# Row halves, four maxima banks and two score banks in three attention cores

## The diff under test

Each unit's q and k tiles hold two heads one above the other, at rows 0 and 64, and two beside each other. A product covers the 48 rows of its half (50 with the maxima), and neighbouring steps alternate between the halves. One k tile serves both products, the values are read where they were computed (no copy), and only the rows of the constant -1 are set ahead. Both kinds of core use banks 0 to 3 for the maxima products and 4 and 5 for the scores (before: 2 and 4 in the causal cores, 4 and 2 in the other). Without a mask one VectorE instruction reduces two banks at once; with a mask VectorE adds the mask and takes the maximum in one instruction that writes back to the bank, and the mask product is gone. Maxima are taken in the order of query blocks. TensorE takes two score products, then two maxima products. The loops over sequences are written out.

```diff
-MAX_ROW = 64
+HALF_ROWS = 64
+MAX_ROW = TERM_ROWS
...
+        self.banks = ctx.enter_context(nc.psum_tensor("banks", [P, 8, 512], F32))
...
+def load_group(eng, b, g, qk_scr, staging, staged):
+
+    q_st, k_st = staging
+    tokens = slice(b * SEQ, (b + 1) * SEQ)
+    q_rows, k_rows = (scr.rearrange("j (d h) t -> (j d) h t", h=HEADS) for scr in qk_scr)
+    for r in range(2):
+        heads, rows = slice(GROUP * g + 2 * r, GROUP * g + 2 * r + 2), slice(HALF_ROWS * r, HALF_ROWS * r + TERM_ROWS)
+        eng.dma_start(q_st[g][rows, :, :], q_rows[:, heads, tokens]).then_inc(staged[g], 16)
+        eng.dma_start(k_st[g][rows, :, :], k_rows[:, heads, tokens]).then_inc(staged[g], 16)
...
+            if mask is not None:
+                nc.vector.memset(mask[:, 0:SEQ - P], 0.0)
+                nc.vector.tensor_copy(mask[:, SEQ - P:SEQ], w["mask"][:, :])
...
-    q_st = [st.sb(f"q_st{s}", [P, GROUP, SEQ], BF16) for s in range(SLOTS)]
-    kM_st = [st.sb(f"kM_st{s}", [P, GROUP, SEQ], BF16) for s in range(SLOTS)]
-    kE_st = [st.sb(f"kE_st{s}", [P, GROUP, SEQ], BF16) for s in range(SLOTS)]
-    v_st = [st.sb(f"v_st{s}", [P, TPS, GROUP, 32]) for s in range(SLOTS)]
...
+    q_st, k_st = ([st.sb(f"{n}{s}", [P, 2, SEQ], BF16) for s in range(SLOTS)] for n in ("q_st", "k_st"))
...
+            for tile in k_st:
+                for r in range(2):
+                    nc.vector.memset(tile[HALF_ROWS * r + 32:HALF_ROWS * (r + 1), :, :], -1.0)
+    return q_st, k_st
...
     STEPS = GROUP * TPS
-    E_BANKS, M_BANKS = (4, 2) if causal else (2, 4)
-    FIRST_BANKS = 4
-    T_STEP = 3
-    e_bank, m_bank, o_bank, t_bank = env.bank[0:E_BANKS], env.bank[E_BANKS:E_BANKS + M_BANKS], env.bank[6], env.bank[7]
+    UNITS = BATCH * GROUPS
+    E_RING, M_RING = 2, 4
+    m_bank, e_bank, o_bank, t_bank = env.bank[0:4], env.bank[4:6], env.bank[6], env.bank[7]
...
+    def half(r):
+        return slice(HALF_ROWS * r, HALF_ROWS * r + TERM_ROWS)
+
+    def with_max(r):
+        return slice(HALF_ROWS * r, HALF_ROWS * r + TERM_ROWS + M_PARTS)
+
+    def m_step(s):
+        qt, j, r = s // GROUP, s % GROUP // 2, s % 2
+        return qt, j, r, 2 * TPS * r + TPS * j + qt
+
+    def e_step(s):
+        kt, j, r = s // GROUP, s % GROUP // 2, s % 2
+        return kt, j, r, 2 * r + j
+
+    def pe_m(pe, i, s):
+        (qt, j, r, _), g, n = m_step(s), i % GROUPS, STEPS * i + s
         if s == 0:
-            pe.wait_ge(staged[g], 64 * (b + 1))
-
-        if not first:
-            pe.wait_ge(max_done, (GROUPS * b + g) * STEPS + s + 1 - M_BANKS + MAX0)
-        elif STEPS * g + s >= FIRST_BANKS:
-            pe.wait_ge(max_done, g * STEPS + s + 1 - FIRST_BANKS + MAX0)
-        out = first_bank(g, s) if first else m_bank[s % M_BANKS]
-        mm = nc.tensor.matmul(out[:, 0:keys_to(qt)], q_st[g][:, h, qt * P:(qt + 1) * P], kM_st[g][:, h, 0:keys_to(qt)],
-                              start=True, stop=not causal)
-        if causal:
-            mm = nc.tensor.matmul(out[:, qt * P:(qt + 1) * P], identb[:, :], mask[:, :], start=False, stop=True)
-        mm.then_inc(m_ready, 1)
-
-    def pe_t(pe, b, g, first=False):
-        i = GROUPS * b + g
-        pe.wait_ge(max_done, MAX0 + STEPS * i + STEPS)
-        if not first:
+            pe.wait_ge(staged[g], 64 * (i // GROUPS + 1))
+        if n >= M_RING:
+            pe.wait_ge(max_done, n + 1 - M_RING if causal else n // 2 + 1 - M_RING // 2)
+        nc.tensor.matmul(m_bank[n % M_RING][:, 0:keys_to(qt)], q_st[g][half(r), j, qt * P:(qt + 1) * P], k_st[g][half(r), j, 0:keys_to(qt)],
+                         start=True, stop=True).then_inc(m_ready, 1)
+
+    def pe_t(pe, i):
+        pe.wait_ge(max_done, STEPS * (i + 1) if causal else STEPS // 2 * (i + 1))
+        if i:
             pe.wait_ge(m_split, i)
-        nc.tensor.transpose(t_bank[0:STEPS, 0:P], rowmax[g % 2][:, :], env.ident[:, :]).then_inc(turned, 1)
-
-    def pe_e(pe, b, g, s):
-        kt, h = divmod(s, GROUP)
+        nc.tensor.transpose(t_bank[0:STEPS, 0:P], rowmax[i % 2][:, :], env.ident[:, :]).then_inc(turned, 1)
+
...
+        (kt, j, r, _), g, n = e_step(s), i % GROUPS, STEPS * i + s
...
+            pe.wait_ge(m_rows[g], 32 * M_PARTS * (i // GROUPS + 1))
+        if n >= E_RING:
+            pe.wait_ge(exp_done, n + 1 - E_RING)
+        nc.tensor.matmul(e_bank[n % E_RING][:, q_from(kt):SEQ], k_st[g][with_max(r), j, kt * P:(kt + 1) * P],
+                         q_st[g][with_max(r), j, q_from(kt):SEQ], start=True, stop=True).then_inc(e_ready, 1)
...
         for h in range(GROUP):
-            mm = nc.tensor.matmul(o_bank[32 * h:32 * (h + 1), q_from(kt):SEQ], v_st[g][:, kt, h, :],
+            mm = nc.tensor.matmul(o_bank[32 * h:32 * (h + 1), q_from(kt):SEQ], v_pad[:, TPS * b + kt, GROUP * g + h, :],
                                   probs[:, kt, h, q_from(kt):SEQ], start=kt == 0, stop=kt == TPS - 1)
...
+    def pe_unit(pe, i):
+        for s in range(0, STEPS, 2):
+            for k in range(2):
+                pe_e(pe, i, s + k)
+            if i + 2 < UNITS:
+                for k in range(2):
+                    pe_m(pe, i + 2, s + k)
+            if s == 0 and i + 1 < UNITS:
+                pe_t(pe, i + 1)
+            if s == GROUP - 2 and i:
+                pe_v(pe, i - 1, TPS - 1)
+            if s % GROUP == GROUP - 2 and s >= GROUP:
+                pe_v(pe, i, s // GROUP - 1)
+
+    def dve_max(dve, i, s):
+        (qt, j, r, col), n = m_step(s), STEPS * i + s
+        if causal:
+            dve.wait_ge(m_ready, n + 1)
+            src, out = m_bank[n % M_RING][:, 0:keys_to(qt)], rowmax[i % 2][:, col:col + 1]
+            nc.vector.tensor_tensor_reduce(out=src, in0=src, in1=mask[:, SEQ - keys_to(qt):SEQ], scale=1.0,
+                                           scalar=-3.0e38, op0=ALU.add, op1=ALU.max, accum_out=out).then_inc(max_done, 1)
+        elif r:
+            dve.wait_ge(m_ready, n + 1)
+            pair = n % M_RING - 1
+            nc.vector.tensor_reduce(rowmax[i % 2][:, col - 2 * TPS:col + 1:2 * TPS], env.banks[:, pair:pair + 2, :], AX.X,
+                                    ALU.max).then_inc(max_done, 1)
+
...
-        i = GROUPS * b + g
+            if i + 2 < UNITS:
+                dve_max(dve, i + 2, s)
+            if s == 2 and i + 1 < UNITS:
+                dve_split(dve, i + 1)
...
+    def sp_maxima(sp, i):
+        g = i % GROUPS
...
-            row = q_st[g][MAX_ROW + j:MAX_ROW + j + 1, :, :].rearrange("p h (t q) -> p (h t) q", q=P)
-            sp.dma_start(row, m_part[g % 2][:, j, :]).then_inc(m_rows[g], 16)
...
+            for r in range(2):
+                row = q_st[g][HALF_ROWS * r + MAX_ROW + j:HALF_ROWS * r + MAX_ROW + j + 1, :, :].rearrange("p h (t q) -> p (h t) q", q=P)
+                sp.dma_start(row, m_part[i % 2][2 * TPS * r:2 * TPS * (r + 1), j, :]).then_inc(m_rows[g], 16)
```

More of the change, by code:

```diff
@@ L51, in __init__ @@
         self.ident = sb("ident", [P, P])
-        self.bank = [ctx.enter_context(nc.psum_tensor(f"bank{i}", [P, 512], F32)) for i in range(8)]
+        self.banks = ctx.enter_context(nc.psum_tensor("banks", [P, 8, 512], F32))
+        self.bank = [self.banks[:, i, :] for i in range(8)]
 class Stage:
@@ L225, in all_sent, with attention8_prep @@
         eng.wait_ge(sem, 16 * len(TERM_RUNS[0]) * len(range(i, units, len(sent))))
[L228 to L239, removed]
+def load_group(eng, b, g, qk_scr, staging, staged):
[6 more added lines that the diff above has]
+        eng.dma_start(k_st[g][rows, :, :], k_rows[:, heads, tokens]).then_inc(staged[g], 16)
+def attention8_prep(env, st, cfg, qk_scr, v_pad, staging, staged, part, sent, mask):
     nc, tag = env.nc, cfg["tag"]
@@ L244, in attention8_prep @@
     weights = dict(cfg["weights"])
-    if consts:
+    if mask is not None:
         weights["mask"] = "causal_mask"
@@ L280, in _ @@
                         sp.wait_ge(sent[i], 16 * len(TERM_RUNS[0]))
-                    sp.wait_ge(v_kept, 1)
                 if u > 2 and u % 2:
-                    load_group(sp, 0, u // 2 - 1, qk_scr, v_pad, staging, staged)
+                    load_group(sp, 0, u // 2 - 1, qk_scr, staging, staged)
             if not cfg["send_late"]:
@@ L433, in _, with attention8_core @@
         def _(dve):
[L434 to L448, removed]
+            for tile in k_st:
+                for r in range(2):
+                    nc.vector.memset(tile[HALF_ROWS * r + 32:HALF_ROWS * (r + 1), :, :], -1.0)
+    return q_st, k_st
+def attention8_core(env, st, cfg, qk_scr, v_pad, o_raw, staging, staged, sent, mask):
     nc, causal = env.nc, cfg["causal"]
     scale = 1.0 / math.sqrt(DH)
-    q_st, kM_st, kE_st, v_st = staging
+    q_st, k_st = staging
     STEPS = GROUP * TPS
-    E_BANKS, M_BANKS = (4, 2) if causal else (2, 4)
-    FIRST_BANKS = 4
-    T_STEP = 3
-    e_bank, m_bank, o_bank, t_bank = env.bank[0:E_BANKS], env.bank[E_BANKS:E_BANKS + M_BANKS], env.bank[6], env.bank[7]
+    UNITS = BATCH * GROUPS
+    E_RING, M_RING = 2, 4
```

(155 more changed lines are left out.)

1 line of the change is left out of this document (removed).

## What the kernel has to compute

```python
# l1a
logits = jnp.einsum('bhqd,bhkd->bhqk', q, k) * scale
logits = logits + (1.0 - mask)[None, None, :, :] * big_neg
attn = jax.nn.softmax(logits, axis=-1)
out = jnp.einsum('bhqk,bhkd->bhqd', attn, v)
...
# l1f
attn = jnp.einsum('bhqd,bhkd->bhqk', q, k) / np.sqrt(DH).astype(np.float32)
attn = jax.nn.softmax(attn, axis=-1)
sa = jnp.einsum('bhqk,bhkd->bhqd', attn, v)
...
# l2a
scores = jnp.einsum('bhtd,bsd->bhts', q, k) / jnp.sqrt(jnp.float32(D))
scores = jnp.where(mask[None, None], scores, -jnp.inf)
probs = jax.nn.softmax(scores, axis=-1)
attn = jnp.einsum('bhts,bsd->bhtd', probs, v)
```

## Where the time went without the edit

| | before |
|---|---|
| median of 3 runs | 2485.5 us (2482.68 to 2486.5) |
| the profiled execution: time, span | 2485.18 us, 2482.9 us |
| busy share PE, DVE, ACT, POOL | 79%, 72%, 41%, 36% |
| mean granted TensorE clock | 0.858 of full speed |
| scores of l1a, first to last start | 807.2 to 960.9 us |
| scores of l1f, first to last start | 1122.6 to 1320.6 us |
| scores of l2a, first to last start | 1562.9 to 1716.4 us |

### Profiler output for the unedited kernel

The page is one execution under the profiler, slowest core; times in us unless marked ns, Lnnn a source line. Parts: engine busy times, 40 slices in busy tenths (PEclk is TensorE's granted clock), DMA queues, the critical chain, the costliest instruction groups (busy, mean ns, idle before and its releaser), DMA issues. The chain is left out here.

```text
span 2482.9 us, 31666 instructions
## 1 busy us (share of the span) xinstructions
PE 1950.1 (79%) x8554; PEld 960.9 (39%) x8554; DVE 1794.4 (72%) x3275; ACT 1009.8 (41%) x1957; POOL 882.1 (36%) x835
## 2 busy tenths in 40 slices
PE   4988988898464996759996884896865888848997
PEld 2433433343252443522223432342641233236775
DVE  4788888886555773278873485784266999969998
ACT  1333433343232663016772101564035666524553
POOL 3566766665111231120000013232001666633443
PEclk8999999999586997579998897998586898858998
DMA  2000000000006450153330006452002000020000
GB/s 84 3 5 5 5 2 5 5 5 1 26 1 159 73 94 13 53 151 62 62 49 10 0 1 167 75 88 33 4 16 51 1 0 0 0 86 1 0 0 18
DMA packets 108078, 87.77 MB, mean 35 GB/s; under 512 B 21446, under 2 KB 102508, under 8 KB 107340
## 3 DMA queue, kind: packets, MB, share of 16 engines
q1 hardware_dynamic: 107404, 86.41, 15.9%
q10 hardware_dynamic: 576, 0.20, 0.0%
HBM read 47.32 MB, written 19.92 MB: 27 GB/s over the span
## 5 line engine op out<-in xcount | busy, mean ns | idle before, releaser
L503 PE MATMUL bank<-stg_kM_st,stg_q_st 128*128 128x512 bf16 (+3 forms) x768 | 255.9, 343 | 67.2 <-PEq L265 55.2
L2182 ACT ACTIVATE l0a_core_probs<-bank 128x512 f32<-128x512 f32 x256 | 152.1, 598 | 324.6 <-PE bank L2095 318.8
L521 PE MATMUL bank<-stg_q_st,stg_kE_st 128*128 128x512 bf16 (+3 forms) x768 | 243.9, 334 | 18.8 <-ACT l1f_core_probs L584 4.9
L1497 POOL TENSOR_TENSOR l3scan_hc<-l3scan_state,l3scan_c_sb 128x512 f32<-128x512 f32 x128 | 162.1, 1269 | 82.1 <-DVE l3scan_state L1479 72.8
L555 DVE TENSOR_REDUCE l1f_core_rowmax<-bank 128x1 f32<-128x512 f32 x256 | 158.7, 680 | 35.8 <-PE bank L503 35.3
L2022 DVE TENSOR_REDUCE l0a_core_rowmax<-bank 128x1 f32<-128x512 f32 x256 | 168.9, 665 | 18.6 <-PE bank L2002 17.1
L1437 PE MATMUL bank<-l3scan_hc,ident 128*128 128x512 f32 x256 | 153.0, 689 | 30.1 <-DVE l3m_zs L1489 21.0
L584 ACT ACTIVATE l1f_core_probs<-bank 128x512 f32<-128x512 f32 x256 | 139.2, 598 | 80.0 <-PE bank L521 80.0
L2212 POOL TENSOR_TENSOR l0a_core_total<-l0a_core_total,l0a_core_probs 128x1024 f32<-128x1024 f32 x64 | 155.0, 2422 | 8.6 <-ACT l0a_core_probs L2182 1.6
L2002 PE MATMUL bank<-l0a_core_k_hi,l0a_core_q_split 128*128 128x512 f32 x256 | 149.8, 594 | 8.2 <-DVE l0a_core_rowmax L2022 5.1
L1479 DVE TENSOR_TENSOR_SCAN l3scan_state<-l3scan_decay,bank 128x512 f32<-128x512 f32 x128 | 153.9, 1208 | 1.5 <-ACT l3scan_decay L1459 1.5
(11 more groups left out here) (509 smaller groups left out, 4538.5 us busy)
## 6 DMA issues: line engine op xcount, KB each, us to landing
l3g_w<-in_l3f_w SPq DMA_DIRECT2D x18, 256.0 KB, 5.6
stg_v_st<-l1a_v_v_pad SPq DMA_DIRECT2D x16, 256.0 KB, 5.1
stg_v_st<-l1f_v_v_pad SPq DMA_DIRECT2D x16, 256.0 KB, 5.0
stg_v_st<-l2a_v_v_pad SPq DMA_DIRECT2D x16, 256.0 KB, 4.9
stg_q_st<-l1a_q_scr SPq DMA_DIRECT2D x16, 192.0 KB, 3.4
stg_kM_st<-l1a_k_scr SPq DMA_DIRECT2D x16, 192.0 KB, 4.3
stg_kE_st<-l1a_k_scr SPq DMA_DIRECT2D x16, 192.0 KB, 4.9
stg_q_st<-l1f_q_scr SPq DMA_DIRECT2D x16, 192.0 KB, 3.5
```

The lines of the kernel that those rows point to most:

```text
L503: mm = nc.tensor.matmul(out[:, 0:keys_to(qt)], q_st[g][:, h, qt * P:(qt + 1) * P], kM_st[g][:, h, 0:keys_to(qt)], start=True, stop=not causal)
L521: nc.tensor.matmul(e_bank[s % E_BANKS][:, q_from(kt):SEQ], kE_st[g][:, h, kt * P:(kt + 1) * P], q_st[g][:, h, q_from(kt):SEQ], start=True, ...
L1497: nc.gpsimd.tensor_tensor(hc[n % HC_RING][:, :], state[n % RING][:, :], c_sb[n % RING][:, :], ALU.mult).then_inc(hc_done, 1)
L2182: nc.scalar.activation(probs[p % 2][:, kt, h, :], e_bank[(p + s + (s >= SUM_AT)) % 2][:, :], ACT.Exp, scale=scale).then_inc(exp_done, 1)
```

## A guess before measuring

It saw TensorE 95% busy in masked units and 98% in unmasked ones, where ScalarE idles behind a value product. Zeroing -6, loads -9, unmasked core -8, masked cores +16 sum to -7 us: 2478 us, range 2442 to 2515.

## Measured

Run time went up by 3.9%.

| | before | after |
|---|---|---|
| median | 2485.7 us (4 runs) | 2581.0 us (4 runs, 2578.68 to 2583.87) |
| ratio | 1 | 1.0386, 95% interval 1.0368 to 1.0404 |
| the profiled execution: span | 2482.9 us | 2581.2 us |
| busy share PE, DVE, ACT, POOL | 79%, 72%, 41%, 36% | 78%, 70%, 39%, 33% |
| mean granted TensorE clock | 0.858 | 0.776 |

The account below looks back on a forecast made before the run.

Parts of the forecast that it names:

- a lower granted clock, once TensorE is less busy, would be worse; it is 1.00 in both cores now: Masked and unmasked cores: a clock loss named as worse than the 2500 us rival, given no size or chance of its own.
- The accumulator adds 0.08 us and VectorE's last four maxima hold up the transpose: Masked cores: accumulator adds 0.08 us per maximum; VectorE goes from 7.6 to 8.9 us per unit; next unit's transpose waits.
- The strongest rival named: Masked cores: accumulator costs 0.15 us or more, VectorE sets 10.8 us per unit, +38 us, 2500 us; slower overall 0.40.
- the 10.1 forecast: Masked cores: expected 10.1 us per unit in place of 9.6, over 32 units.
- Two score banks cost: Masked cores: score banks fall from four to two, part of the +16 us there together with VectorE's maxima.
- the term of +16 us for the masked cores: Masked cores: 10.1 us per unit in place of 9.6 over 32 units, from fewer score banks and VectorE's accumulator maxima.
- Two heads in different rows should run together, and the unmasked core gains 8 us: Unmasked core: paired heads overlap in TensorE, the hole shrinks about 0.1 us in 3.1: -6 us, and -2 before first score.
- Zeroing gives 6 us, the loads 9, and 2 more ahead of the unmasked core: Ahead of the cores: smaller memsets -6 us, two of four copies dropped -9 us, before the unmasked core's first score -2.
- the 3 us of its loads: Preparation of each core: two of four copies go, shortening ScalarE's 5.16 us wait for stores; 3 us per core taken.

## Review

### Why the prediction was wrong

The forecast was 2478 us, a gain of 7 us; measured were 2581.0 us, a loss of 95.

**The main cause.** The maxima and score products now cover 48 or 50 of TensorE's 128 rows, and with them TensorE was granted 0.51 of its full clock in the two masked (causal) cores, the lower of its two levels (1.2 GHz), where it was granted 1.00 (2.4 GHz) before. With products over all 128 rows put back, and the banks, the order of products and VectorE's instructions of the change kept, the clock was 1.00 again and the kernel took 2497.8 us: 83 of the 95 us. The two masked cores, 156.3 and 156.1 us before, took 204.9 and 205.2 us with the change and 159.5 and 158.4 us with full rows. With half of the rows and the two products of a pair one after the other, the clock stayed at 0.50, so it is the rows that lose it and not the overlap.

**The step that failed: "a lower granted clock, once TensorE is less busy, would be worse; it is 1.00 in both cores now".** The forecast named the clock, tied it to the busy share, and gave it neither a time nor a place in the sum. That was the wrong quantity to watch: in the masked cores TensorE was nearly as busy after the change as before it (93% against 95%). When the two products of each pair were put into the same half, so that they ran one after the other, TensorE was 100% busy over a stretch of 120 us and was granted 0.50, and the kernel took 2723.1 us; with full rows it was 88% busy and was granted 1.00. In the masked cores TensorE did not work less of the time; it worked over fewer rows, and the clock that was 0.50 at their entry stayed at or near it. The Trainium skill says in "TensorE: Matmul & The Clock Gate", Part 1, that a hardware block sets the clock from how busy TensorE has been recently. By busy time as the profile counts it, the stretch of 100% at 0.50 disagrees, and the measurement decides.

**At half clock TensorE sets the pace.** A 512-wide value product took 1.93 us instead of 1.06, and TensorE was 93% busy in the masked cores. The price is larger than the products' own, as score, maxima and value products stand in one queue and ScalarE waits for its next score behind all of them, 59.1 of 120 us in the first masked core.

**"The accumulator adds 0.08 us and VectorE's last four maxima hold up the transpose": mis-sized, and not what bound.** The forecast took 683 ns for a 512-wide maximum and 0.08 us, an estimate that no row gave, for its accumulator. The main part took 725 ns and the accumulator read 142 ns, which adds up to more; but each read ran beside the next main part, so that maxima came every 0.65 us. With full rows VectorE was busy 74.29 / 156 x 17 = 8.1 us per masked unit, where 7.6 was measured before and 8.9 was forecast. With a plain reduction in its place, the mask left out, the profiled masked cores took 204.0 and 205.3 us, as long as with it, and the kernel 2566.3 us. The strongest rival named, VectorE setting the pace of the masked cores for a time of 2500 us, is refuted: at half clock by this run, and at full clock because a masked unit took 9.8 us with full rows and the new instruction in, not the rival's 10.8 nor the 10.1 forecast.

**"Two score banks cost": right in kind, and the term of +16 us for the masked cores too large at full clock.** The kernel before, with two banks for the scores and four for the maxima in the masked cores in place of four and two, took 2498.3 us, 12 us more than before, at a clock of 0.99. With full rows and all of the change's banks, order and VectorE instructions, the two masked cores lost 5.5 us together, where the forecast had 16 us for the banks and VectorE.

**"Two heads in different rows should run together, and the unmasked core gains 8 us": right mechanism, no gain.** Two 512-wide score products ended within 0.39 us, the time of one; with full rows a pair took 0.60. The Trainium skill states in "TensorE: Matmul & The Clock Gate", Part 3, that products in different row groups run concurrently; the trace agrees. At full clock four exponentials recurred every 3.15 us with the overlap and every 3.38 us without it, so the overlap did shorten the beat. But they recurred every 3.10 us before the change. What the forecast left out is that something else in the change, with two score products and then two maxima products and one reduction over two banks, costs the unmasked core more than the overlap gives; which part of it, no run isolates. Of the 16.8 us that the core lost, 16 x (12.7 - 12.4) = about 5 us are this slower beat (12.7 from 134 ScalarE instructions in 100 us, 12.4 from 137 before). The remaining 12 us I put down to the lower clock in its first 35 us and again near its end; no run isolates this either. With full rows the clock was 1.00 throughout, and the core still took 214.0 us in place of 217.6 (200.8 before), with the overlap gone.

**"Zeroing gives 6 us, the loads 9, and 2 more ahead of the unmasked core": right in sum.** The stretches ahead of the three cores gave 10.4, 4.3 and 1.6 us, 16.3 in all, where 17 were forecast; the third is smaller than the 3 us of its loads. The wait at the end of the first preparation fell from 5.16 to 2.35 us.

**What stays open.** Whether the masked cores could hold the full clock if they entered with it: added products over all rows at their entry, narrow or wide, did not raise it. So how much work over how many rows earns the clock is not worked out here; the runs show that all products over 128 rows did, and that half-row ones did not in the masked cores. And what the kernel would take with full rows and four score banks in the masked cores was not run: with two banks and full rows it lost 13.2 us in the unmasked core and 5.5 us in the masked ones, and gained about 8 us elsewhere.

### What to carry to other kernels

Before packing small products into row groups, look at what else earns the clock in that stretch: here the packing took a pair of products from 0.60 to 0.39 us at full clock, and halved the clock of the whole queue in two of three cores; zero rows that looked like waste were worth 83 us. After any change to the shape of matmuls, read the granted clock by stretch before the busy shares; 100% busy at 0.50 looks healthy in every other column. And compare a gain with the order of instructions that it needs: the overlap took 0.23 us off every four exponentials, and the new order and reductions added 0.28.

### What the runs showed of the hardware

- Maxima and score products over 48 and 50 rows, with value products over all rows behind every four of each, kept TensorE 100% busy for a stretch of 120 us and were granted 0.50 throughout; with maxima and score products over 128 rows, 88% busy, it was granted 1.00. In every added row at least one of the two operands is zero.
- Near the end of the unmasked core, with score and value products alone, TensorE was granted 0.50 at 85% busy with half rows (10 us) and 1.00 at 76% busy with full rows (20 us).
- At the entry of a masked core, one wide bf16 product over all rows between every two half-row ones, TensorE 92 to 100% busy, left the clock at 0.50, as did two narrow f32 ones over all rows, 100% busy.
- In the unmasked core, with overlapping half-row pairs and four value products over all rows behind every two pairs of each kind, the clock did rise, from 0.59 on average in the first 43 us to 1.00; without the overlap it did not.
- An addition with a maximum accumulator is two VectorE instructions in the trace: 725 ns for 128x512 and 142 ns for the read, which runs beside the next main part: one came every 0.65 us.
